# Skewing DTW distances through DRAM with lag 2, reordering context and K/V work, and moving an affine to VectorE

### What is the reference?

```python
D = sqrt(maximum(aa + bb - 2.0 * ab, 0.0))           # 77 x 256 per batch, x is layer-normed
R = _dtw_cost(D)                                     # r = d_ij + min(up, left, diag), row by row
i_idx, j_idx, valid = _backtrack(R, T1, T2)
x = x + tanh(g_xattn[0]) * expanded                  # context rows put along the path
...
h = gelu(bitlinear(layernorm(x), w1, b1))            # 256 -> 1024
h = layernorm(h, ln2_g, ln2_b)                       # (h - mu) * rsqrt(var + eps) * g + b
h = bitlinear(h, w2, b2)                             # rows are quantised by their largest value
...
k = layernorm(kv_in @ Wk, k_g, k_b); v = kv_in @ Wv  # 77 rows x 768 per batch
```

### What does the change do?

The distances of a batch go to DRAM with one store and come back skewed with one strided load; the DRAM table is first filled with the BIG constant. The lag goes from 1 to 2, so the table has 89 steps in place of 83, and a step's shuffle fetches the next step's border. All context transposes, squares and norms come before the loop over batches. `kvT` has two buffers, and a batch's keys are evicted before the next batch's are normalised. In the FFN, GpSimd's two operations on w become a part of VectorE's first one and a second one on VectorE.

```diff
-CH, LAG = 7, 1
+CH, LAG = 7, 2
...
+            sp.wait_ge(s_init, 1)
+            sp.dma_start(dist_dram.rearrange("b (s n) -> (b s) n", s=SLOT), dist.rearrange("p w t -> p (w t)"))\
+              .then_inc(s_fill, 16)
...
+    def take(sp, b):
+
+        src = bass.AP(dist_dram.tensor, b * BLOCK + FRONT, [[CW * STEPS - LAG, CH], [1, CW * STEPS]])
+        sp.dma_start(dist[b * SLOT + 1:(b + 1) * SLOT].rearrange("p w t -> p (w t)"), src).then_inc(s_dist, 16)
...
             for b in range(B):
                 sp.wait_ge(s_dr, b + 1)
-                for c in range(CH):
-                    j = c * CW
-                    while j < min((c + 1) * CW, TQ):
-                        h, p0 = divmod(j, P)
-                        n = min((c + 1) * CW - j, P - p0)
-                        q, w = b * SLOT + 1 + c, j - c * CW
-                        sp.dma_start(dist[q:q + 1, w:w + n, c * LAG:c * LAG + S],
-                                     drow[p0:p0 + n, 2 * b + h, :]).then_inc(s_dist, 16)
-                        j += n
+                sp.dma_start(dist_dram[b, FRONT:FRONT + TQ * STEPS].rearrange("(h p t) -> p h t", h=2, p=P)[:, :, 0:S],
+                             drow[:, 2 * b:2 * b + 2, :]).then_inc(s_put[b], 16)
+                if b:
+                    sp.wait_ge(s_put[b - 1], 16)
+                    take(sp, b - 1)
+            sp.wait_ge(s_put[B - 1], 16)
+            take(sp, B - 1)
...
-            context(0)
-            context(1)
+            for b in range(B):
+                context(b)
             normalise(0)
+            normalise(1)
             for b in range(B):
+                transposed(b)
                 if b + 2 < B:
-                    context(b + 2)
-                if b + 1 < B:
-                    normalise(b + 1)
-                transposed(b)
+                    normalise(b + 2)
                 if b:
                     roots(b - 1)
...
+            keep_context(0)
             for b in range(B):
-                act.wait_ge(s_kvTp, b + 1)
-                if b:
-                    act.wait_ge(s_v, b)
-                for k in range(KD):
-                    act.activation(kvT[:, k, :], m.bank(5)[:, 0, k * S:(k + 1) * S], ACT.Identity,
-                                   bias=vbT[:, k:k + 1], scale=vgT[:, k:k + 1]).then_inc(s_kvTc, 1)
+                if b + 1 < B:
+                    keep_context(b + 1)
                 act.wait_ge(s_k, b + 1)
...
+                if b:
+                    keep_keys(b - 1)
                 act.wait_ge(s_kbias, b + 1)
                 act.wait_ge(s_kssq, b + 1)
                 act.activation(kn[b % 2], kraw[b % 2], ACT.Identity, bias=ksum[:, 4, b:b + 1],
                                scale=ksum[:, 3, b:b + 1]).then_inc(s_kn, 1)
-                if b:
-                    keep_keys(b - 1)
...
                 dve.tensor_tensor(diag, above[:, 1:CW + 1], above[:, 0:CW], ALU.min).then_inc(s_min, 1)
+                if LAG <= t + 1 < STEPS:
+                    border(t + 1)
                 if t >= LAG:
-                    dve.stream_shuffle(row[:, 0:1], cost[:, t + 1 - LAG, CW:CW + 1], to_right).then_inc(s_shf, 1)
                     dve.wait_ge(s_shf, t - LAG + 1)
...
-            def affine2(t, p):
-
-                wait(q["t2"], t + 1)
-                pool.tensor_tensor(w[p], w[p], g2, ALU.mult).then_inc(q["n2"], 1)
-                wait(q["n2"], t + 1)
-                pool.tensor_tensor(w[p], w[p], c2, ALU.add).then_inc(q["h2"], 1)
...
+                dve.scalar_tensor_tensor(w[p], z[p], neg2[p], g2, ALU.add, ALU.mult).then_inc(q["t2"], 1)
+
+            def affine2(t, p):
                 wait(q["r2"], t + 1)
-                dve.tensor_scalar(w[p], z[p], neg2[p], r2[p], ALU.add, ALU.mult).then_inc(q["t2"], 1)
+                wait(q["t2"], t + 1)
+                dve.scalar_tensor_tensor(w[p], w[p], r2[p], c2, ALU.mult, ALU.add).then_inc(q["h2"], 1)
```

More of the change, by code:

```diff
@@ L118, in sem @@
         return nc.alloc_semaphore(name)
+    BLOCK = SLOT * CW * STEPS
+    FRONT = LAG * (CH - 1)
+    dist_dram = nc.dram_tensor("dist_dram", [B, BLOCK], F32, kind="Internal").ap()
     early, arena = m.early, m.arena
@@ L130, in align @@
     ctxT = early.take(P, B * KD * S).rearrange("p (b k s) -> p b k s", b=B, k=KD)
-    csq = early.take(P, 3 * KD * S).rearrange("p (u k s) -> p u k s", u=3, k=KD)
     square, root = (early.take(P, 4 * S).rearrange("p (u h s) -> p u h s", u=2, h=2) for _ in range(2))
@@ L151, in align @@
     kvn = arena.take(S, B * D).rearrange("p (b d) -> p b d", b=B)
-    kvT = arena.take(P, KD * S).rearrange("p (k s) -> p k s", k=KD)
+    kvT = [arena.take(P, KD * S).rearrange("p (k s) -> p k s", k=KD) for _ in range(2)]
+    csq_at = arena.at
     kraw = [arena.take(S, INNER) for _ in range(2)]
     kn = [arena.take(S, INNER) for _ in range(2)]
+    after = arena.at
+    csq = arena.take(P, B * KD * S, at=csq_at).rearrange("p (b k s) -> p b k s", b=B, k=KD)
+    csum = arena.take(P, B * S).rearrange("p (b s) -> p b s", b=B)
+    assert arena.at <= after
+    arena.at = after
     diag = arena.take(B * SLOT, CW)
@@ L182, in align @@
     s_st, s_mv, s_v1, s_r, s_sh, s_n2 = map(sem, "stats mv var_eps rstd shift norm2".split())
-    s_cT, s_cTc, s_csq, s_xn, s_xT, s_xTc = map(sem, "cT cTcopy csquare xn xT xTcopy".split())
-    s_D, s_a, s_sq, s_rc, s_quo, s_dr, s_dist = map(sem, "distp square sqrt recip quot drow ld_dist".split())
+    s_cT, s_cTc, s_csq, s_csum, s_xn, s_xT, s_xTc = map(sem, "cT cTcopy csquare csum xn xT xTcopy".split())
+    s_fill, s_cn, s_D, s_a, s_sq, s_rc, s_quo, s_dr, s_dist = map(sem, "st_fill cnorm distp square sqrt recip quot drow ld_dist".split())
+    s_put = [sem(f"st_dist{b}") for b in range(B)]
     s_min, s_scan, s_shf = map(sem, "dtw_min dtw_scan dtw_left".split())
@@ L206, in spread @@
         return dst.rearrange("p (g j) -> p g j", g=16), src
+    def take(sp, b):
+        src = bass.AP(dist_dram.tensor, b * BLOCK + FRONT, [[CW * STEPS - LAG, CH], [1, CW * STEPS]])
+        sp.dma_start(dist[b * SLOT + 1:(b + 1) * SLOT].rearrange("p w t -> p (w t)"), src).then_inc(s_dist, 16)
+    CTX_BANKS = (2, 3, 6, 7)
     with nc.Block() as block:
@@ L217, in _ @@
             sp.dma_start(wv, a["L1_xattn_Wv"].rearrange("(k p) n -> p k n", p=P)).then_inc(s_kv, 16)
-            sp.wait_ge(s_init, 1)
+            sp.wait_ge(s_fill, 16)
             for b in range(B):
                 sp.wait_ge(s_dr, b + 1)
-                for c in range(CH):
-                    j = c * CW
-                    while j < min((c + 1) * CW, TQ):
-                        h, p0 = divmod(j, P)
-                        n = min((c + 1) * CW - j, P - p0)
-                        q, w = b * SLOT + 1 + c, j - c * CW
-                        sp.dma_start(dist[q:q + 1, w:w + n, c * LAG:c * LAG + S],
-                                     drow[p0:p0 + n, 2 * b + h, :]).then_inc(s_dist, 16)
-                        j += n
+                sp.dma_start(dist_dram[b, FRONT:FRONT + TQ * STEPS].rearrange("(h p t) -> p h t", h=2, p=P)[:, :, 0:S],
[5 more added lines that the diff above has]
+            take(sp, B - 1)
             for r in range(SEGS):
@@ L331, in context @@
                 act.wait_ge(s_cT, b + 1)
-                if b >= 3:
-                    act.wait_ge(s_D, b - 2)
-                bank = m.bank(2 + b % 2)[:, 0, 0:KD * S].rearrange("p (k s) -> p k s", k=KD)
+                bank = m.bank(CTX_BANKS[b % 4])[:, 0, 0:KD * S].rearrange("p (k s) -> p k s", k=KD)
                 act.activation(ctxT[:, b], bank, ACT.Copy, scale=-2.0).then_inc(s_cTc, 1)
-                act.activation(csq[:, b % 3], bank, ACT.Square).then_inc(s_csq, 1)
+                act.activation(csq[:, b], bank, ACT.Square).then_inc(s_csq, 1)
             def normalise(b):
@@ L415, in _, with keep_context @@
             act.wait_ge(s_gTc, 1)
-            for b in range(B):
-                act.wait_ge(s_kvTp, b + 1)
-                if b:
-                    act.wait_ge(s_v, b)
-                for k in range(KD):
-                    act.activation(kvT[:, k, :], m.bank(5)[:, 0, k * S:(k + 1) * S], ACT.Identity,
-                                   bias=vbT[:, k:k + 1], scale=vgT[:, k:k + 1]).then_inc(s_kvTc, 1)
+            def keep_context(b):
+                act.wait_ge(s_kvTp, b + 1)
+                if b >= 2:
+                    act.wait_ge(s_v, b - 1)
+                for k in range(KD):
+                    act.activation(kvT[b % 2][:, k, :], m.bank(5)[:, 0, k * S:(k + 1) * S], ACT.Identity,
+                                   bias=vbT[:, k:k + 1], scale=vgT[:, k:k + 1]).then_inc(s_kvTc, 1)
+            keep_context(0)
+            for b in range(B):
+                if b + 1 < B:
+                    keep_context(b + 1)
                 act.wait_ge(s_k, b + 1)
@@ L457, in turn_context @@
             def turn_context(b):
-                if b >= 2:
-                    pe.wait_ge(s_csq, b - 1)
+                if b >= 4:
```

(50 more changed lines are left out.)

### What does the profiler show before the change?

The page is one execution under the profiler, slowest core; times in us unless marked ns, Lnnn a source line. Parts: engine busy times, 40 slices in busy tenths (PEclk is TensorE's granted clock), DMA queues, the critical chain, the costliest instruction groups (busy, mean ns, idle before and its releaser), DMA issues. The chain is left out here.

```text
span 955.2 us, 14606 instructions
## 1 busy us (share of the span) xinstructions
PE 700.1 (73%) x4166; PEld 569.7 (60%) x4167; DVE 572.7 (60%) x1425; ACT 299.6 (31%) x512; POOL 326.6 (34%) x475
## 2 busy tenths in 40 slices
PE   2714654544654644799999999626999999999993
PEld 2612222222332222588888888525999999999992
DVE  3527899469999985577777775382333334333331
ACT  2584434446667763233333333100000000000000
POOL 5300011117667663121222210122344445444431
PEclk9766767755556555899999999657999999999997
DMA  7003110030000001000000000294656656665654
GB/s 268 12 15 97 33 26 2 1 116 0 1 0 0 0 1 46 1 12 23 18 18 22 24 23 23 76 347 149 177 166 186 196 168 173 200 176 166 194 136 104
DMA packets 47173, 81.09 MB, mean 85 GB/s; under 512 B 10683, under 2 KB 34035, under 8 KB 46931
## 3 DMA queue, kind: packets, MB, share of 16 engines
q1 hardware_dynamic: 38451, 68.28, 22.7%
q0 software_dynamic: 7488, 10.23, 5.1%
q10 hardware_dynamic: 1184, 1.98, 0.6%
HBM read 68.71 MB, written 11.53 MB: 84 GB/s over the span
## 5 line engine op out<-in xcount | busy, mean ns | idle before, releaser
L1782 PEld LDWEIGHTS banks<-arena,early 128*128 128x128 f32 x1248 | 146.8, 194 | 3.6 <-issue 1.7
L1782 PE MATMUL banks<-arena,early 128*128 128x128 f32 x1248 | 147.2, 277 | 1.1 <-ACT arena L1756 1.1
L1793 PE MATMUL banks<-late,arena 128*128 x624 | 141.0, 380 | 0.0
L1793 PEld LDWEIGHTS banks<-late,arena 128*128 128x128 f32 x624 | 115.9, 191 | 13.9
L1815 DVE TENSOR_TENSOR arena<-banks,arena 128x1024 f32<-128x1024 f32 x39 | 47.8, 1225 | 112.9 <-PE banks L1782 112.9
L1756 ACT ACTIVATE arena<-banks 128x256 f32<-128x256 f32 x39 | 14.9, 383 | 289.0 <-PE banks L1772 289.0
L549 PE MATMUL banks<-late,arena 128*77 128x384 f32 x128 | 58.5, 625 | 47.6 <-ACT arena L421 47.6
L1744 POOL DMA_INDIRECT sum_dram<-arena x39 | 63.3, 1622 | 29.3 <-POOL arena L1742 28.4
L549 PEld LDWEIGHTS banks<-late,arena 128*77 128x77 f32 x128 | 23.6, 192 | 78.5 <-ACT arena L421 48.9
L1823 DVE TENSOR_TENSOR arena<-banks,keep 128x256 f32<-128x256 f32 x39 | 16.6, 425 | 69.0 <-PE banks L1793 69.0
L1242 PE MATMUL banks<-late,arena 128*128 128x384 f32 x128 | 49.6, 535 | 1.2 <-DVE arena L1380 0.6
(11 more groups left out here) (281 smaller groups left out, 1457.0 us busy)
## 6 DMA issues: line engine op xcount, KB each, us to landing
early<-in_L_ffn_W_dram SPq DMA_DIRECT2D x39, 1024.0 KB, 5.1
late<-in_L_ffn_W_dram SPq DMA_DIRECT2D x8, 1024.0 KB, 12.4
sum_dram<-keep SPq DMA_DIRECT2D x17, 128.0 KB, 1.7
keep<-in_x_dram SPq DMA_DIRECT2D x4, 512.0 KB, 9.5
arena<-in_L_ffn_w_dram SPq DMA_DIRECT2D x2, 1024.0 KB, 11.2
y_dram<-keep SPq DMA_DIRECT2D x16, 128.0 KB, 1.7
out_dram<-sum_dram SPq DMA_DIRECT2D x4, 512.0 KB, 5.8
early<-early SPq DMA_DIRECT2D x35, 38.0 KB
```

Of the source, the lines that this page charges most:

```text
L1782: mm = pe.matmul(h_ps[p][:, j, :], w1[p][:, k, j * P:(j + 1) * P], xT[p][:, k * P:(k + 1) * P], start=(k == 0), stop=(k == KD - 1))
L1793: mm = pe.matmul(y_ps[p], hT[p][:, k * P:(k + 1) * P], w2[:, bass.ds(of[2], 1), k, :].rearrange("p e d -> p (e d)"), start=(k == 0), stop= ...
```

### How fast was the old version?

| What | us |
|---|---|
| Median of runs; profiled execution; its span | 955.83; 956.99; 955.2 |
| VectorE's distances end; recurrence runs | 53.7; 74.0 to 126.2 |
| Path search ends; first operation of the FFN | 177.9; 196.4 |
| K/V loop on ScalarE | 81.7 to 195.9 |
| K/V turn on ScalarE: kvT, key eviction, value eviction, square, normalise, key columns | 0.72, 0.81, 0.86, 0.93, 1.03, 1.91 |
| GpSimd's two 128x1024 operations in the FFN, each tile | 2.37 and 2.40 |
| VectorE's 128x256 operations in the FFN: alone; beside them | 0.47; 1.0 to 2.2 |
| VectorE busy between 240 and 280 us | 37.79 of 40 |
| Store of 128 KB from SBUF to DRAM, issue to landing | 1.7 |

### What was predicted before the run?

The K/V loop was taken to bound the opening, with VectorE's path the limit once it shrank, and a 94% busy VectorE the FFN; 956 - 44 (opening) - 8 (FFN) = 904 us, range 888 to 922.

### What happened to the run time?

Change in run time: -4.9%.

The changed kernel took 910.85 us (median of 4 runs, 902.75 to 913.71) against 957.16 us of the kernel before (4 runs, 955.25 to 959.24): ratio 0.9511, 95% interval 0.9451 to 0.9571. The profiled execution of the changed kernel was its fastest, 902.75 us with a span of 900.7 us; the traced one of the kernel before took 956.99 us with a span of 955.2.

The account below looks back on a forecast made before the run.

Parts of the forecast that it names:

- opening: Stage before the FFN: its block was to close near 152 instead of 196 us, -44 us.
- The K/V loop: In the opening: it set the end; without TensorE's 6.39 us wait a turn it would end near 140 to 150 us.
- The turn: One pass of the K/V loop: about 8 us instead of some 14, so 64 instead of 114 us.
- The skew through DRAM: Between last distance and recurrence: one store and one load take about 6 us instead of a 19.99 us wait, -14.
- The recurrence: In VectorE's path: 89 steps of 0.55 us, 49 us, against 83 of 0.62, 51.5 us: -2.5.
- The distances: Start of the opening: context work up front brings the last distance from 53.7 to about 43 us, -10.
- The FFN: Stage after the opening, VectorE 94% busy: -8 us over 16 tiles, between -20 and +10.
- new work on VectorE: In the FFN: one added operation of about 1.25 us a tile, another growing from 0.82 to 1.25: +1.7 us.
- hold-up by GpSimd: In the FFN: without GpSimd's 4.8 us of full-width work, VectorE's lengthened short operations shrink: about -2.3 us a tile.

### Why was the prediction right, and which terms were off?

The prediction was 904 us (888 to 922), from an opening shorter by 44 us and an FFN shorter by 8; measured were 910.85 us, and by the traced execution, the fastest, 41.1 and 11.6 us of the 54.5 between the two spans. The main cause is that the opening lasted as long as the longer of two chains, and the change shortened both: the K/V loop, which had ended it at 196 us while VectorE stood idle for 18.45 us, and VectorE's chain behind it.

**The K/V loop had to go first.** The prediction said that the loop set the end, that a second buffer for the transposed context (kvT) would take TensorE's wait of 6.39 us out of each turn, and that VectorE would then be the limit. With all of the change VectorE waited 1.00 us at the close of the block. With the loop alone put back as it was the FFN began at 186.6 us, VectorE waited 30.86 us, and the kernel took 945.31 us. With the loop alone put into the kernel before, the FFN began at 180.8 us and the kernel took 939.10 us, against 958.70 of the kernel before: the loop gives no more than VectorE's idle time, and the rest of the opening's gain needs VectorE's chain. The turn was forecast at 8 us and was 6.4 on average, 5.7 at its best; the loop was forecast to end at 140 to 150 us and ended at 129.1. A batch's matmuls took 5.3 us in place of 6.9, at a mean granted clock of 0.93 and not 0.74. This term was too cautious and did not matter, since the loop was no longer the limit.

**The skew through DRAM.** The 20 us between the last distance and the recurrence were forecast to become 6 and became 5.3. This step was right. The reason is sharper than the prediction had it: the 64 small copies stood back to back in one queue for 41.9 us, 0.655 us each, from the first distance on. With the copies alone put back, the recurrence began at 70.5 us, 3.4 earlier than before, as the first copy was issued at 27.0 and not at 30.5 us, and the kernel took 928.15 us. Earlier distances are therefore worth little without the store and the load. The Trainium skill, "DMA: Bandwidth & Descriptors", section "Issuing engines are not separate DMA queues", calls the sequencer's time to initiate a DMA usually small relative to the DMA; here it was not small. A copy of at most 11.1 KB took 0.655 us to issue and, by the last one, at most 1.6 us more to land, and 64 issues in a row were the limit.

**The recurrence: the term that was wrong.** Forecast was a step of 0.55 us in place of 0.62 and 2.5 us less; measured were 0.62 again, for 89 steps instead of 83, and 2.9 us more. The failing step was to take the first step of the kernel before, which has no shuffle in front of its scan and no wait for one, as the price of every step with lag 2, in which a slot runs two steps behind its left neighbour. Lag 2 did take the shuffle's result off the scan's path, but a wait for it stayed in front of the scan beside the wait for the minimum. That wait was for the shuffle of the step before, which had ended well before it (at 48.26 us for the scan at 48.84). With it moved ahead of the minimum, in place of a weaker one there, the step fell to 0.55 us and the whole recurrence to 49.3 us, 3.0 less than before: the price of a step was right, and it needed this. The second step of the changed kernel, in which a shuffle runs but no scan waits for one, took 0.54 us as well. What exactly costs the 0.07 us stays open.

**The distances: a term that changes from one execution to the next.** Forecast was an end at 43 us in place of 53.7, by context work moved ahead of the loop. The traced execution of 902.75 us had 41.9. A second trace of the same program, of an execution of 913.70 us, had 49.7: a batch took 4.0 and not 2.5 us, because TensorE's eight distance matmuls took 1.83 and not 1.01 us. The loop is a chain from TensorE to VectorE and back, in which TensorE waits only for VectorE, 0.66 us a batch in both, so the length of its matmuls is in the period. That is some 8 of the 11.0 us between the two executions. Of six traces with this loop, two had the distances at 41.9 and 43.3 us and four at 49.7 to 51.3. So the forecast of -10 was met in the faster kind alone, by luck; in the others the term gave 2.4 to 4.0 us. The granted clock was 0.50 in the one and 1.00 in the other of the two executions, but three other traces with matmuls of 1.83 us read 1.00, so the cause of the longer matmuls stays open. No run puts the context work alone back, so how much it gives at one and the same speed of TensorE is not shown either.

**The FFN.** The prediction set 1.7 us a tile of new work on VectorE against 2.3 us of hold-up by GpSimd and got -8 us, with a wide margin (16 tiles of these two are -9.6). It was -11.6: the FFN took 164.9 us in five traces with the affine on VectorE, give or take 0.4, and 176.3 to 176.6 us in the three with it on GpSimd. With the affine alone put back the kernel took 922.53 us. VectorE's 128x256 operations with two operands in SBUF took 0.95 to 1.87 us on average beside GpSimd's and take 0.47 to 0.49 without them, which is 2.2 us a tile for the three of them; one with an operand in PSUM took 0.478 us either way. The new work was 1.6 us a tile: the operation that grew to 1.28 us had taken 0.99 on average and not 0.82. VectorE's busy share of 94%, too, was that of 40 us; over the whole FFN before it was 88%. The Trainium skill, "SBUF — State Buffer", section "SBUF: two separate sides", says that VectorE and GpSimd share a pair of ports as an exclusive lock, which an operation of VectorE with two SBUF inputs needs against one of GpSimd that reads SBUF. The rows agree with that, down to the operation from PSUM.

In the traced execution of 913.70 us the opening ended 11.4 us later than forecast, 5.4 of it from the recurrence and 6.7 from the distances, and the FFN gave 3.6 us more than forecast. Errors of both signs so cancel in part. The median of 910.85 us lies above the forecast for the same reasons if its executions were of this kind; those were not traced.

### What carries over to other kernels?

When a block ends with two engines' chains, price each to its end: shortening the longer one gives at most the gap to the other (15.6 us here, of 18.45 us of idle time), and shortening the shorter one counts only where the longer has made room. Work moved from GpSimd to a VectorE that is already full can still pay, if GpSimd's operations lengthen VectorE's own: read the same operation's time with and without the neighbour. And a dependency that has been moved a step ahead may give nothing while a wait for it still stands in front of the next operation, even one that is met in time. Last, trace the same program twice before a difference of 1% is put down to a change.

### What did the runs show of the hardware?

- An issue of a small copy on SyncE's queue took 0.655 us, 64 of them 41.9 us back to back, in three programs alike; the store and the load that replaced them took 0.37 us each to issue.
- The same program had TensorE at a granted clock of 1.00 between 24 and 40 us in one execution and of 0.50 in another, though TensorE was busy for 6.7 of 8 us (28 to 36 us) in the second and for 6.0 in the first. The Trainium skill, "TensorE: Matmul & The Clock Gate", Part 1 on the clock gate, says that the point of the change varies from run to run with where the kernel starts. The two traces agree that it varies; what decides it, no run here shows. In three other runs (copies put back, affine put back, wait moved) the clock column reads 1.00 from 20 to 48 us while the same eight matmuls took 1.83 us: the duration of a known matmul tells more than the column.
- A second wait in front of a 64x37 scan on VectorE, for an operation that had already ended, went with 0.07 us a step (0.62 against 0.55 us).
- VectorE's 128x256 operations with two operands in SBUF took 0.95 to 1.87 us on average in an FFN with GpSimd's 128x1024 operations, and 0.47 to 0.49 without; with one operand in PSUM it was 0.478 us in both.
